# First tile of a fused recurrent-gate and ternary-weight FFN kernel on 8 cores: weight sums moved between engines, full-width norm sums, paired norm application

### Which function is being tuned?

```python
def reference(x, W_r, W_i, lambd, W_fc, ln_w, ln_b, W_proj):   # x: 16 x 2048 x 1024
    x = x + gates(layernorm(x), W_r, W_i, lambd)
    x = x + ffn(layernorm(x), W_fc, ln_w, ln_b, W_proj)        # the second norm
    return x

def gates(x, W_r, W_i, lambd):
    r = sigmoid(einsum('btd,ed->bte', x, W_r))
    i = sigmoid(einsum('btd,ed->bte', x, W_i))
    log_a = 8.0 * r * log_sigmoid(lambd)
    b = sqrt(maximum(1.0 - exp(2.0 * log_a), 0.0)) * (i * x)
    # h[t] = exp(log_a[t]) * h[t-1] + b[t]
    return linear_scan(exp(log_a), b)

def absmean(W):
    gamma = mean(abs(W)) + 1e-6        # needs all of W before any of it is quantised
    return sign(W) * minimum(round(abs(W / gamma)), 1.0)

def ffn(x, W_fc, ln_w, ln_b, W_proj):
    h = gelu(einsum('btd,hd->bth', x, absmean(W_fc)))          # 4096 hidden
    return einsum('bth,dh->btd', layernorm(h, ln_w, ln_b), absmean(W_proj))
```

### What was edited?

- Before the first gates, ScalarE sums 3 W_fc tiles (was 4) and VectorE 1 (was 2, tiles 4 and 5). Each of the 8 gate steps is then followed by one VectorE sum, tiles 4 to 11 (was tiles 6 to 12 after steps 1 to 7).
- The first tile's norm 2 uses `stat_full`: per chunk, one matmul of the f32 data and one of the bf16 squares, each with 128 columns of ones, so that the sums stand on all partitions; `sums_out` and `sums_mm` are not called there. Chunks 0 to 4 are summed at gate steps 3 to 7, the last three behind them.
- In `rows_var` (every norm) the square that VectorE waits for is issued ahead of the scaled copy.
- The first tile's norms are applied to two chunks per instruction (`apply_ln_pair`), chunks 0 and 1 of norm 1 excepted.
- The remaining sums are dealt out anew: VectorE has tiles 14, 16 and, behind the application of norm 2, 23, 27 and 31 (was 16 to 18, 21 and, behind the application, 31 alone); ScalarE the rest.

```diff
--- before.py
+++ after.py
@@ -249,6 +249,15 @@
         st_use[0] = st_use[1] = tk
         return tk
 
+    def stat_full(prep, k, c):
+
+        p.wait("tensor", *prep[1:], tok_ones)
+        if c == 0:
+            p.wait("tensor", *s_free[0], *s_free[1])
+        p.quiet("tensor", lambda E: E.matmul(pS[:, :], ones_f[:, :], ch(xb[k % 2], c), start=(c == 0), stop=(c == ND - 1)))
+        st_use[prep[0]] = p.op("tensor", lambda E: E.matmul(pQ[:, :], ones_bf[:, :], ch(stq, prep[0]), start=(c == 0), stop=(c == ND - 1)))
+        return st_use[prep[0]]
+
     def sums_out(tok_stat, buf, dst, old):
 
         p.wait("scalar", tok_stat, *old)
@@ -263,9 +272,8 @@
     def rows_var(tok_stat, bS, bQ, free, n, RS, MB, old, of_s=1.0):
 
         p.wait("scalar", tok_stat, *old)
-        p.op("scalar", lambda E: E.activation(MB[:, :], bS[:, :], AF.Copy, scale=-of_s / n))
         ts = p.op("scalar", lambda E: E.activation(RS[:, :], bS[:, :], AF.Square, scale=of_s / n))
-        free[0] = [ts]
+        free[0] = [p.op("scalar", lambda E: E.activation(MB[:, :], bS[:, :], AF.Copy, scale=-of_s / n))]
         p.wait("vector", tok_stat, ts)
         tv = p.op("vector", lambda E: E.scalar_tensor_tensor(RS[:, :], bQ[:, :], 1.0 / n, RS[:, :], ALU.mult, ALU.subtract))
         free[1] = [tv]
@@ -286,6 +294,7 @@
         p.quiet("scalar", lambda E: E.activation(cst[:, 1:2], cst[:, 0:1], func))
 
     def rows_b(tok_rs, RS, MB):
+
         p.wait("vector", tok_rs)
         tk = p.op("vector", lambda E: E.tensor_tensor(MB[:, :], MB[:, :], RS[:, :], ALU.mult))
         p.wait("vector", tk)
@@ -309,6 +318,18 @@
         ln_tok[(k, key, c)] = tk
         applied[:] = [tk]
         return tk
+
+    def apply_ln_pair(k, c, key):
+
+        two = lambda ap: ap.rearrange("p (a t) -> p a t", a=2)
+        row = lambda r: r[:, :].unsqueeze(1).to_broadcast([128, 2, T])
+        src, out = xb[k % 2][:, c * T:(c + 2) * T], ln[k % 2][:, c * T:(c + 2) * T]
+        p.wait("vector", x_tok[(k, c)], x_tok[(k, c + 1)], *applied)
+        tk = p.op("vector", lambda E: E.tensor_tensor(two(tmp[:, :]), two(src), row(rs_t), ALU.mult))
+        p.wait("vector", tk)
+        tk = p.op("vector", lambda E: E.tensor_tensor(two(out), two(tmp[:, :]), row(mb_t), ALU.add))
+        ln_tok[(k, key, c)] = ln_tok[(k, key, c + 1)] = tk
+        applied[:] = [tk]
 
 
     mm_tok, a_tok, q_tok, l3_tok, qm_tok, e5_tok, x1_tok, scan_tok = {}, {}, {}, {}, {}, {}, {}, {}
@@ -404,7 +425,9 @@
         gates_mm(k, e)
         if pe_fill:
             pe_fill()
-        if e in (4, 6):
+        if k == 0 and e >= 3:
+            stat_full(prep2[e - 3], 0, e - 3)
+        if k > 0 and e in (4, 6):
             stat_pair(prep2, e - 4, pS, s_free, direct(k))
         t1 = gates_act_1(k, e)
         if mid:
@@ -661,8 +684,10 @@
     tok_clam = p.op("scalar", lambda E: E.activation(lnmc[:, :], lnmc[:, :], AF.Ln, scale=8.0))
     r1 = rows_a(tk, pY[0], pY[1], y_free, D, rs_t, mb_t, applied)
     rows_b(r1, rs_t, mb_t)
-    for c in range(ND):
-        apply_ln(0, c, 1)
+    apply_ln(0, 0, 1)
+    apply_ln(0, 1, 1)
+    for c in range(2, ND, 2):
+        apply_ln_pair(0, c, 1)
 
     fc_abs = {}
 
@@ -680,44 +705,40 @@
         act_abs.append(fc_abs[h])
 
     p.wait("scalar", *y_free[0], *y_free[1])
-    for h in range(4):
+    for h in range(3):
         fc_abs_act(h, None)
-    for h in (4, 5):
-        fc_abs_dve(h)
-    DURING_GATES = {1: 6, 2: 7, 3: 8, 4: 9, 5: 10, 6: 11, 7: 12}
+    fc_abs_dve(3)
     prep2 = {}
     for e in range(ND):
         gate_step(0, e, prep2, copy_on=None)
-        if e in DURING_GATES:
-            fc_abs_dve(DURING_GATES[e])
-    stat_pair(prep2, 4, pS, s_free, 0)
+        fc_abs_dve(4 + e)
+    stat_full(prep2[5], 0, 5)
     gates_e5(0, 7)
     prep2[6] = stat_prep(0, 6, x1_tok[(0, 6)], None)
     gates_scan(0, 7)
     gates_x1(0, 7)
-    for h in (13, 14):
+    stat_full(prep2[6], 0, 6)
+    for h in (12, 13):
         fc_abs_act(h, None)
     prep2[7] = stat_prep(0, 7, x1_tok[(0, 7)], None)
+    st2 = stat_full(prep2[7], 0, 7)
+    fc_abs_dve(14)
+    r2 = rows_var(st2, pS, pQ, s_free, D, rs_t, mb_t, applied, 32.0)
     fc_abs_act(15, None)
-    for h in (16, 17, 18):
+    fc_abs_dve(16)
+    r2 = rows_rs(r2, rs_t)
+    rows_b(r2, rs_t, mb_t)
+    fc_abs_act(17, None)
+    y_free[0] = y_free[1] = [fc_abs[17]]
+    p.wait("scalar", x1_tok[(0, 7)])
+    for h in (*range(18, 23), *range(24, 27), *range(28, 31)):
+        fc_abs_act(h, (t_q, t_a)[len(act_abs) % 2][:, :])
+    for c in range(0, ND, 2):
+        apply_ln_pair(0, c, 2)
+    for h in (23, 27, 31):
         fc_abs_dve(h)
-    st2 = sums_out(stat_pair(prep2, 6, pS, s_free, 0), pS, rs_t, applied)
-    st2 = sums_mm(st2, rs_t, pS, pQ, s_free)
-    fc_abs_act(19, None)
-    y_free[0] = y_free[1] = [fc_abs[19]]
-    r2 = rows_var(st2, pS, pQ, s_free, D, rs_t, mb_t, applied, 32.0)
-    p.wait("scalar", x1_tok[(0, 7)])
-    fc_abs_act(20, t_a[:, :])
-    r2 = rows_rs(r2, rs_t)
-    fc_abs_dve(21)
-    rows_b(r2, rs_t, mb_t)
-    for c in range(ND):
-        apply_ln(0, c, 2)
-    for h in range(22, 31):
-        fc_abs_act(h, (t_q, t_a)[h % 2][:, :])
-    p.wait("scalar", fc_abs[29], fc_abs[30])
-    fc_abs_dve(31)
-    p.wait("tensor", fc_abs[30], fc_abs[31])
+    p.wait("scalar", *act_abs[-2:])
+    p.wait("tensor", act_abs[-1], fc_abs[31])
     tok_inv_fc = total_to_inv(0, 0)
```

### What did one profiled run look like?

One profiled execution on the slowest core, in us unless ns is written; L12 is line 12 of the kernel. 1 busy time (PEld: TensorE's weight loads), 2 busy tenths in 40 slices (PEclk: granted clock), 3 DMA queues, 4 the chain that ended last, 5 costly groups with the idle time before them and its releaser, 6 DMA issues.

```text
span 1352.8 us, 18484 instructions; the slowest of 8 cores (1345.7 to 1352.8 us)
## 1 busy us (share of the span) xinstructions
PE 1237.1 (91%) x6144; PEld 525.1 (39%) x6264; DVE 842.5 (62%) x1522; ACT 755.3 (56%) x1166; POOL 23.7 (2%) x44
## 2 busy tenths in 40 slices
PE   2744777989999999999999999999999999999998
PEld 0212223444444444444444444444444434444443
DVE  3687767876557737666557836676557835676333
ACT  3687797853558363864458363864468273851320
POOL 2000001200000000000000000000000000000000
PEclk8876889999999999999999999999999999999999
DMA  9962774522000210012000210012000210000001
GB/s 179 291 214 92 226 242 160 171 94 76 1 1 25 62 40 1 8 48 71 0 1 24 63 40 0 9 47 71 1 1 24 72 30 1 9 31 24 1 24 39
DMA packets 32783, 85.14 MB, mean 63 GB/s; under 512 B 4016, under 2 KB 4016, under 8 KB 32688
## 3 DMA queue, kind: packets, MB, share of 16 engines
q1 hardware_dynamic: 26928, 67.16, 15.8%
q0 software_dynamic: 5760, 16.78, 4.8%
HBM read 71.34 MB, written 16.78 MB: 65 GB/s over the span
## 4 chain that ended last, share of the span: by engine, by line
PE 72%; ACT 11%; issue 6%; DVE 6%; DMA 5%; SPq 0%; DVEq 0%; ACTq 0%; POOL 0%; POOLq 0%
PE yp L566 30%; PE gp L443 25%; PE gp L324 12%; PE pS L470 2%; DMA wp_f<-wfc 2%; DMA wp_f<-wp 1%; PE pS L260 1%; ACT g_f L453 1%; ACT gp L336 1%; ACT qi L638 1%; ACT gp L342 1%; DMA wi_q<-wi 1%; PE pS L242 1%; PE yp L242 1%; ACT t_a L346 1%
## 5 line engine op out<-in xcount | busy, mean ns | idle before, releaser
L443 PE MATMUL gp<-ln,wfc_f 128*128 128x512 bf16 x1996 | 459.9, 384 | 7.3 <-DVE wfc_f L644 3.0
L566 PE MATMUL yp<-g_f,wp_f 128*128 128x512 bf16 x2004 | 451.2, 379 | 3.5 <-DVE tmp L582 1.0
L453 ACT ACTIVATE g_f<-gp 128x512 bf16<-128x512 f32 x256 | 151.9, 597 | 341.7 <-PE gp L443 336.9
L443 PEld LDWEIGHTS gp<-ln,wfc_f 128*128 128x128 fp8e4 x2048 | 196.2, 99 | 267.6 <-issue 49.4
L566 PEld LDWEIGHTS yp<-g_f,wp_f 128*128 128x128 fp8e4 x2048 | 198.1, 98 | 252.3 <-issue 17.8
L459 DVE TENSOR_TENSOR gsq_f<-g_f 128x512 bf16<-128x512 bf16 x256 | 108.7, 425 | 233.7 <-ACT g_f L453 217.1
L324 PE MATMUL gp<-ln,wr_q 128*128 128x512 bf16 x498 | 125.2, 389 | 19.8 <-DVE ln L308 12.1
L324 PE MATMUL gp<-ln,wi_q 128*128 128x512 bf16 x502 | 123.9, 388 | 7.2 <-DVE t_q L367 6.7
L487 DVE TENSOR_SCALAR g_f<-g_f,lnw_pp 128x512 bf16<-128x512 bf16 x256 | 86.9, 347 | 18.5 <-PE pS L470 18.5
L336 ACT ACTIVATE gp<-gp 128x1024 f32<-128x1024 f32 x64 | 64.4, 1007 | 41.2 <-PE gp L324 41.2
L324 PEld LDWEIGHTS gp<-ln,wr_q 128*128 128x128 bf16 x512 | 48.6, 99 | 88.3 <-issue 37.2
(11 more groups left out here) (153 smaller groups left out, 1062.1 us busy)
## 6 DMA issues: line engine op xcount, KB each, us to landing
wp_f<-wp SPq DMA_DIRECT2D x32, 512.0 KB, 6.3
y<-xb SPq DMA_DIRECT2D x64, 256.0 KB, 2.2
xb<-x SPq DMA_DIRECT2D x48, 256.0 KB, 3.2
ln<-wp POOLq DMA_DIRECT2D x10, 512.0 KB, 5.1
wp_f<-wp POOLq DMA_DIRECT2D x9, 512.0 KB, 6.0
xb<-x SPq DMA_DIRECT2D x8, 512.0 KB, 7.0
wfc_f<-wfc SPq DMA_DIRECT2D x8, 512.0 KB, 20.4
g_f<-wfc SPq DMA_DIRECT2D x8, 512.0 KB, 18.1
```

The lines of the kernel that those rows point to most:

```text
L443: fn = lambda E, d=d: E.matmul(bank(h % 4), wfc_q[:, h * D + d * 128:h * D + (d + 1) * 128], ch(ln[k % 2], d), start=(d == 0), stop=(d == ...
L453: gelu_tok[(k, h)] = p.op("scalar", lambda E: E.activation(ch(g_sb, h), bank(h % 4), AF.Gelu))
L566: fn = lambda E, kh=kh: E.matmul(pY[b][:, :], wp_q[:, (d * NH + kh) * 128:(d * NH + kh + 1) * 128], ch(g_sb, kh), start=(kh == 0), stop=(k ...
```

### How fast was the old version?

| | us |
|---|---|
| time before, median of 3 | 1354.14 |
| profiled execution, its own time | 1354.36 |
| span of its slowest core (core 4) | 1352.8 |
| spans of the 8 cores | 1345.7 to 1352.8 |
| TensorE busy in the span | 1237.1 (91%) |
| VectorE / ScalarE busy in the span | 842.5 (62%) / 755.3 (56%) |
| TensorE busy, 90 to 110 us (mean granted clock 0.50) | 4.00 of 20 |
| VectorE / ScalarE busy, 90 to 110 us | 15.00 / 16.91 of 20 |
| first FFN matmul of the first tile | at 119.57 |

### Did it help?

Change in run time: -0.23%.

| | before | after |
|---|---|---|
| median time, us | 1354.05 | 1351.17 |
| ratio after / before, 95% interval | | 0.9977 [0.9968, 0.9986] |
| span of the slowest core in the profiled execution, us | 1352.8 | 1350.4 |
| mean span of the 8 cores, us | 1349.7 | 1348.0 |

A forecast was written before the change was run, and what follows sets the result against it. A ScalarE and VectorE chain was taken to bound the first 120 us; 3.3 + 2.4 + 0.3 + 1.2 - 2.4 = 4.8 us gained, perhaps partly taken back in the FFN phase, giving 1349.6 us, range 1345.5 to 1353.5.

The forecast's parts named there:

- What bounds the stage: First 120 us: a chain of ScalarE and VectorE work bounds the kernel, not TensorE; everything later starts from its end.
- The forecast's reserve: First FFN phase: waits for W_proj tiles and ScalarE's quantisation may take back a part of the gain; no size given.
- its strongest rival: FFN phase not earlier, or full-width f32 matmuls delay the gates' matmuls: 1357 us, within 2%; no chance of its own.
- Norm-2 sums: Last chunk's matmuls to first read of the sums: full-width pair takes about 2.5 us instead of 4.95, 2.4 gained.
- First gates: First gate step: with tile 5 moved behind, VectorE's operation runs near 45.2 instead of 48.46, 3.3 us gained, all passing through.
- The reordered square: Norm 2: issuing the square ahead of the scaled copy may give 0.3 us more.
- Paired application: Application of norm 2: eight chunks at 1.4 us become four pairs at about 2.5, 1.2 us gained.
- Two more sums at the end: Behind norm 2's application: three VectorE sums of 1.21 us each in place of one, 2.4 us lost.
- ScalarE's longer list: Behind norm 2's application: ScalarE's sums should end just before VectorE's three sums.

### Why was the prediction right, with a gain half too high?

The measured gain is 3.1 us (ratio 0.9977 [0.9968, 0.9986]); 4.8 were forecast. Its main cause is the full-width norm-2 sum of the first tile: 2.3 us on every core, and put alone into the kernel before it made it 2.0 us faster (ratio 0.9985 [0.9976, 0.9995]). The second is that VectorE no longer stands in front of the first gates in the sum of a landing tile. With that part alone put back, the changed kernel lost 1.9 us of its gain (ratio to before 0.9991 against 0.9977). Two more VectorE sums behind the norm took 2.3 us of the whole back.

- **What bounds the stage: right.** The forecast said that the first 120 us are a chain of ScalarE and VectorE work and that the rest starts from its end. With 5.3 us of sums added behind norm 2, the four cores at an unchanged clock ended as much later: from the weight total's matmul to the end they took 1236.6 us as a mean, against 1236.4 before and 1236.2 after the change as means of eight cores. The three executions of that kernel in which no core had a lowered clock took 1356.1 to 1356.7 us, about 5 above the changed kernel. The forecast's reserve, that the first FFN phase may take back a part, did not come true. Nor did its strongest rival, that the full-width f32 matmuls hold up the gates' own: from the first to the last gate step it was 38.60 us before and 38.61 after.

- **Norm-2 sums, 2.4 us forecast: right, 2.34 measured.** From the gate operation of step 7 to the logarithm it went from 14.02 to 11.68 us on every core. The full-width pair (one f32 matmul of two passes and one bf16 matmul) was put at about 2.5 us; it took 2.57 us to ScalarE's read. The granted clock was 0.50 there (1.2 GHz); it had been 1.00 up to 80.4 us and fell in a stretch (80.4 to 84.7) in which TensorE was busy for 0.14 us. By "TensorE: Matmul & The Clock Gate" of the Trainium skill, Part 1, the reduced clock is the default state and activity releases it; the trace agrees, since the two f32 passes took 1.10 us at 79.23, behind a gate step's matmuls and at a granted clock of 1.00, and 2.05 us at 0.50 in each of the last three chunks.

- **First gates, 3.3 us forecast: the mechanism was right, this term was mis-sized.** The forecast said that VectorE "stands in the sum of tile 5" and that "all of it moves through". Both hold. But 3.3 us was read from the one core that the page showed, the slowest, whose stall (6.07 us from ScalarE's first gate exponential to VectorE's first gate operation) was the longest of the eight. On it the gate operation did move from 48.46 to 45.52, 2.94 us: 2.05 from the shorter stall and 0.89 because the exponential came earlier, of which a mean core gained only 0.16 from the norm-1 rows on. Four of the eight cores had their tile in time and a stall of 3.71 us, and the change can take nothing from them; it made theirs 4.02, since ScalarE's second pass followed 1.41 us behind the first instead of 1.10 (the cause was not found). The mean stall of the kernel before was 4.39 and 4.77 in two executions and 4.02 after, so the release gives 0.4 to 0.8 us to the average core and up to 2.6 to a late one. The metric takes the slowest core, and that is not always the one that was latest at 115 us, because from there on the cores' own times spread over 1233.8 to 1239.0 us. The latest core at the total's matmul gained 3.6 us (115.96 to 112.38), the mean core 1.5; the time gained 3.1. An estimate of what the release is worth in the metric: with 4.02 put for each core's stall and the rest of its span as it was, the longest of the eight spans becomes 0.8 and 1.2 us shorter in the two executions of the kernel before, 2.5 with the norm-2 sums alone changed, and 2.0 in the kernel with the first gates' sums put back, whose time measured 1.9 us above the changed kernel. So the term was worth 0.8 to 2.5 us and not 3.3.

- **The reordered square, 0.3 us forecast: wrong, nothing measured.** The changed kernel with the old norm-2 sums put back kept the square ahead of the copy and took 14.02 us over that stretch, as the kernel before. VectorE gets its operand earlier, but the logarithm stands behind an absolute sum in ScalarE's queue (it starts at 95.88, while VectorE is done at 95.26), so its start is set by ScalarE's own queue: square, copy and sum, in either order.

- **Paired application, 1.2 us forecast: too high.** A pair was put at 2.5 us and took 2.67 where another followed, so norm 2 gained 0.74 (11.20 to 10.46). Norm 1's pairs, which the sum left out, gained 0.2 up to the first gate exponential. With single chunks put back the total's matmul came 0.92 us later as a mean; the times (0.9980 [0.9970, 0.9990] against 0.9977) are too coarse to show it.

- **Two more sums at the end, 2.4 us lost: right, 2.26 measured.** This is the price of the new dealing of sums: they follow the norm's application on the engine that the chain runs through. The forecast had ScalarE's longer list end just before VectorE's; it ended at 109.81, 2.3 us before VectorE (112.15). So one of the last three sums was on the wrong engine: by an estimate from these rows (1.13 us per sum on VectorE, 1.04 on ScalarE) the total would come about 1.1 us earlier with it on ScalarE. That was not run.

On core 4 the terms are 2.94 + 2.34 + 0.74 - 2.26 = 3.76 us, and that core's total matmul did come 3.77 us earlier (115.96 to 112.19). So about 1.0 of the missing 1.7 us lies in the sizes of terms (0.4 first gates, 0.3 reordered square, 0.5 pairs, against 0.1 to 0.2 at the sums). The other 0.7 is argued to lie in having taken one core for the metric; the time alone does not show it, since its interval spans 1.9 to 4.3 us. That the core's first gates came as near the forecast as 2.94 is partly luck, since 0.89 of it lies ahead of the stall. What stays open is a more exact share of the stall in the time: its size on the latest core varied by 0.5 us between the two executions of the kernel before (6.07 and 6.59), and which cores are late changes from one execution to the next.

### What carries over to other kernels?

Before a wait for data is priced, read it on every core and in more than one execution: a wait for a landing transfer was there on half of the cores, another half each time, and the page shows the slowest core, where it can be longest; stages without such a wait agreed within 0.07 us on all. Where an in-order queue holds optional work in front of chain work, move the optional work behind it, but count what it then adds at the end of the chain, and deal it so that both engines end together. Reordering instructions of one queue gains nothing when the next link of the chain stands behind all of them.

### What did the runs show of the hardware that was not expected?

- An instruction that widened from 512 to 1024 f32 elements per partition on VectorE went from 0.69 to 1.23 us, and a dependent pair of them from 1.40 to 2.67 us start to start: joining two saves 0.13 us where another pair follows, and 0.33 at the last one, from whose start to the next sum it was 2.47 us.
- A full-width f32 matmul of 512 columns, two records, took 1.10 us behind dense matmuls at a granted clock of 1.00 and 2.05 us at 0.50 between sparse ones.
- In the first gate step, the second of two dependent ScalarE passes followed 1.10 us behind the start of the first on all eight cores in the four traces of kernels with the old dealing of sums there, and 1.41 us on all eight in the four with the new one, though the first took 1.0 us in both cases. How long ScalarE had been idle does not decide it: 0 to 4.8 us with 1.10, 1.4 to 7.9 us with 1.41. Core 4 after the change, and core 5 before:

```profile
41.50 1.01 ACT L357 ACTIVATE gp<-gp 128x1024 f32<-128x1024 f32 x1 [3.90 <-PE gp L345]
42.91 1.01 ACT L363 ACTIVATE gp<-gp 128x1024 f32<-128x1024 f32 x1 [0.40 <-ACT gp L357]
```

```profile
41.36 1.01 ACT L336 ACTIVATE gp<-gp 128x1024 f32<-128x1024 f32 x1 [4.52 <-PE gp L324]
42.46 1.01 ACT L342 ACTIVATE gp<-gp 128x1024 f32<-128x1024 f32 x1
```

The cause was not found. With the norm-2 sums alone changed, a gap of 0.37 us stands ahead of another dependent ScalarE instruction, also on all eight cores.
